# First table staged in the node-row buffer, loads split and reordered, store landings awaited behind the barriers

**Profile.** The page is one execution under the profiler, slowest core; times in us unless marked ns, Lnnn a source line. Parts: engine busy times, 40 slices in busy tenths (PEclk is TensorE's granted clock), DMA queues, the critical chain, the costliest instruction groups (busy, mean ns, idle before and its releaser), DMA issues.

```text
span 4082.7 us, 132241 instructions
## 1 busy us (share of the span) xinstructions
PE 3425.8 (84%) x44688; PEld 2652.2 (65%) x44688; DVE 2534.6 (62%) x7140; ACT 955.6 (23%) x2805; POOL 2968.6 (73%) x3149
## 2 busy tenths in 40 slices
PE   6888888888899999999867777777777888888885
PEld 5666666666677777777645555555555666666664
DVE  4666665666666666666445656566565677767765
ACT  2222222222223233323221111111111222222222
POOL 4777777777777777777557777777777777777773
PEclk8999999999999999999889999989989899999997
DMA  6333333333343444444323333333333344343342
GB/s 189 88 88 88 87 88 87 88 87 88 88 112 107 118 119 111 111 118 115 96 72 86 86 85 87 86 86 86 86 86 87 108 110 107 100 110 106 101 109 68
DMA packets 323338, 400.72 MB, mean 98 GB/s; under 512 B 100507, under 2 KB 263855, under 8 KB 323007
## 3 DMA queue, kind: packets, MB, share of 16 engines
q0 software_dynamic: 151376, 260.30, 24.0%
q1 hardware_dynamic: 170992, 139.14, 11.9%
q10 hardware_dynamic: 894, 0.33, 0.0%
HBM read 315.02 MB, written 82.80 MB: 97 GB/s over the span
## 4 chain that ended last, share of the span: by engine, by line
POOL 42%; issue 26%; PE 21%; DMA 4%; DVE 4%; ACT 1%; POOLq 1%; ACTq 0%; DVEq 0%; SPq 0%
POOL work L613 42%; PE ps L680 8%; PE ps L641 4%; DMA work<-table,work 3%; PE ps L686 2%; PE ps L984 2%; PE ps L974 1%; PE ps L627 1%; PE ps L981 1%; PE ps L986 1%; DVE work L764 1%; DVE work L760 1%; DMA table<-work 1%; PE ps L629 1%; DVE work L785 1%
## 5 line engine op out<-in xcount | busy, mean ns | idle before, releaser
L613 POOL DMA_INDIRECT work<-table,work x3126 | 2955.1, 945 | 1018.4 <-issue 932.1
L680 PE MATMUL ps<-work 128*48 128x96 f32 (+3 forms) x31260 | 1570.1, 255 | 552.8 <-DVE work L764 543.5
L680 PEld LDWEIGHTS ps<-work 128*48 128x48 f32 x31260 | 1492.8, 130 | 756.4 <-issue 634.0
L785 DVE SCALAR_TENSOR_TENSOR work<-ps,dst_win,y_all 128x192 f32<-128x192 f32 x3126 | 1085.2, 410 | 406.2 <-PE ps L641 391.0
L641 PE MATMUL ps<-w2s,work 100*128 100x192 f32 (+1 forms) x6256 | 983.5, 349 | 1.1 <-ACT work L635 1.1
L641 PEld LDWEIGHTS ps<-w2s,work 100*128 100x128 f32 (+1 forms) x6256 | 756.4, 192 | 349.7 <-issue 346.0
L759 DVE TENSOR_TENSOR work<-ps,work 128x256 f32<-128x256 f32 (+1 forms) x782 | 329.7, 422 | 979.2 <-DMA work<-table,work 978.6
L724 ACT ACTIVATE work<-ps 128x224 f32<-128x224 f32 x782 | 278.7, 356 | 2045.1 <-PE ps L686 1979.2
L686 PE MATMUL ps<-work 112*48 112x224 f32 x3120 | 581.8, 373 | 0.0
L635 ACT ACTIVATE work<-ps 100x512 f32<-100x512 f32 (+1 forms) x782 | 382.2, 489 | 213.0 <-PE ps L627 179.2
L764 DVE TENSOR_TENSOR work<-ps,work 128x384 f32<-128x384 f32 (+1 forms) x782 | 428.6, 548 | 0.0
(11 more groups left out here) (114 smaller groups left out, 942.8 us busy)
## 6 DMA issues: line engine op xcount, KB each, us to landing
acc<-work SPq DMA_DIRECT2D x1564, 42.0 KB
work<-table,work POOLq DMA_INDIRECT x3126
work<-acc SPq DMA_DIRECT2D x32, 672.0 KB
attr_sb<-attr SPq DMA_DIRECT2D x392, 24.0 KB
attr_sb<-attr SPq DMA_DIRECT2D x392, 16.0 KB
table<-work POOLq DMA_DIRECT2D x16, 240.0 KB, 5.9
x_all<-x_rows SPq DMA_DIRECT2D x16, 240.0 KB
table<-work SPq DMA_DIRECT2D x16, 240.0 KB
```

The source lines that it names most:

```text
L613: pool.indirect_dma_start(gath[:, QT * j + q, :], None, table[l], bass.IndirectOffsetOnAxis(ap=src_i[:, j // 2, QT * (j % 2) + q:QT * (j % ...
L680: ins = nc.tensor.matmul(ps_acc[h * HALF:h * HALF + WIN, c:c + w], onehot[:, b, q, a * WIN:(a + 1) * WIN], m, start=q == 0 and c == 0, sto ...
L785: v.scalar_tensor_tensor(onehot[:, b, q, :].rearrange("p (a w) -> p a w", a=4), ps_iota[b].unsqueeze(1).to_broadcast([P, 4, WIN]), dst_win ...
```

**Timings so far.**

| | before |
|---|---|
| median of 3 runs | 4086.11 us |
| profiled execution, its own time | 4084.62 us |
| its span in the trace | 4082.7 us |
| GpSimd busy | 2968.6 us (73%) |
| TensorE busy | 3425.8 us (84%) |
| VectorE busy | 2534.6 us (62%) |
| ScalarE busy | 955.6 us (23%) |
| bytes moved by DMA | 400.72 MB, mean 98 GB/s |

**Task.**

```python
h0, h1 = _fctp_scalar_attr(x0, x1, z, W_l1_0, W_l1_1)      # the table
h = silu(edge_features @ W_fc1 / sqrt(NEF))
w = h @ W_fc2 / sqrt(RN)
e0, e1 = h0[edge_src], h1[edge_src]                         # the gather
m0a = w0 * e0 * y0
m0b = w3 * einsum('eui,ei->eu', e1, y1) / sqrt(3.0)
m1a = (w1 * e0)[:, :, None] * y1[:, None, :]
m1b = w2[:, :, None] * (e1 * y0[:, :, None])
ns = segment_sum(concatenate([m0a, m0b], axis=1), edge_dst, N) * inv
nv = segment_sum(concatenate([m1a, m1b], axis=1), edge_dst, N) * inv
...
x = layernorm(x + layer0(x, ...))
x = layernorm(x + layer1(x, ...))     # same shape, plus cos(angle) * sc + sin(angle) * conv
```

**Modification.**

- The first table's chunks are written into x_all, each at its own place, instead of 4 staging buffers; ScalarE no longer waits for a store to land before it takes a chunk.
- Of y and src only the first 16 and 32 tiles are loaded in the setup. The rest (y 3.2 MB, src 0.8 MB) and the zeros for the tails of acc (0.9 MB) are issued on SyncE's queue after the barrier, behind the first attribute loads; VectorE and ScalarE await them after the first four quads, SyncE awaits the zeros before its third attribute load.
- Layer 0's first matrices are loaded ahead of x and awaited alone; layer 1's, and the node weights, come at the end of the setup's loads. VectorE awaits and scales them after the first quad of layer 0.
- dst_pt is loaded behind the second part of x, z on ScalarE's queue; TensorE's broadcast of the window bases comes after chunk 3 instead of 5.
- GpSimd waits for the table stores' landing after the barrier (both layers), ahead of its gathers; SyncE awaits its stores only at the end of layer 1, and the barrier behind layer 1 is gone.

The general program gets the same waits; that part of the diff is left out here.

```diff
         src_g = carve(g_, [P, QT]).bitcast(I32)
         gflush = carve(g_, [P, QT, ACC])
 
-        TB = 4
         p_ = [0]
         xt_a0 = carve(p_, [P, TILES * P])
         xt_b0 = carve(p_, [CH * V0, NC * P])
-        tab0 = carve(p_, [P, TB, CH, FEAT])
         dst_i = carve(p_, [P, T]).bitcast(I32)
         later = carve(p_, [P, T])
...
         def act_setup(act):
 
-            for l, L in enumerate(layers):
-                act.dma_start(lin1r[l][0:S0, :], L["lin1"][0]).then_inc(lin1_loaded, 16)
-                act.dma_start(lin1r[l][S0:P, :], L["lin1"][1][0:2 * V0, 0:2 * V0]).then_inc(lin1_loaded, 16)
-                act.dma_start(lin1b[l][:, :], L["lin1"][1]).then_inc(lin1_loaded, 16)
-            for l, L in enumerate(layers):
-                for r in range(2):
-                    act.dma_start(w1s[l][r * V0:r * V0 + L["nef"], :], L["w1"]).then_inc(w_loaded, 16)
-                for r in range(l + 1):
-                    act.dma_start(w2s[l][r * HALF:r * HALF + L["hid"], :], L["w2"]).then_inc(w_loaded, 16)
+            L = layers[0]
+            act.dma_start(lin1r[0][0:S0, :], L["lin1"][0]).then_inc(lin1_loaded, 16)
+            act.dma_start(lin1r[0][S0:P, :], L["lin1"][1][0:2 * V0, 0:2 * V0]).then_inc(lin1_loaded, 16)
+            act.dma_start(z_all[:, :], t["z"]).then_inc(z_loaded, 16)
+            fc_weights(act, 0)
+
+        def fc_weights(eng, l):
+            L = layers[l]
+            for r in range(2):
+                eng.dma_start(w1s[l][r * V0:r * V0 + L["nef"], :], L["w1"]).then_inc(fc_loaded, 16)
+            for r in range(l + 1):
+                eng.dma_start(w2s[l][r * HALF:r * HALF + L["hid"], :], L["w2"]).then_inc(fc_loaded, 16)
 
...
         NODE_WEIGHTS = [w for l in range(2) for w in node_weights(l)]
-        W_LOADED = 16 * (7 + len(NODE_WEIGHTS))
+        NODE_WEIGHTS += [(lin1r[1][0:S0, :], layers[1]["lin1"][0]),
+                         (lin1r[1][S0:P, :], layers[1]["lin1"][1][0:2 * V0, 0:2 * V0]),
+                         (lin1b[1][:, :], layers[1]["lin1"][1])]
+        SRC_FIRST, Y_FIRST = 4 * GT, 4 * QT
         X_PARTS = ((0, 2), (2, 7), (7, NC))
 
         def setup_sp(sp):
+            sp.dma_start(lin1b[0][:, :], layers[0]["lin1"][1]).then_inc(lin1_loaded, 16)
             for n, (c0, c1) in enumerate(X_PARTS):
                 cols = slice(c0 * CH * P, min(c1 * CH, TILES) * P)
                 sp.dma_start(xt_a0[:, cols], t["x_t"][0:P, cols]).then_inc(x_loaded[n], 16)
...
-                    sp.dma_start(xt_b0[0:V0, (NC - 1) * P:NC * P], t["x_t"][P:FEAT, full:full + P]).then_inc(xb_loaded, 16)
-                    sp.dma_start(z_all[:, :], t["z"]).then_inc(z_loaded, 16)
+                    sp.dma_start(xt_b0[0:V0, (NC - 1) * P:NC * P], t["x_t"][P:FEAT, full:full + P]
+                                 ).then_inc(xb_loaded, 16)
+                elif n == 1:
                     sp.dma_start(dst_i, t["dst_pt"]).then_inc(dst_loaded, 16)
-            sp.dma_start(src_all[:, :], t["src_pt"]).then_inc(src_loaded, 16)
-            sp.dma_start(y_all[:, :, :], t["y"]).then_inc(y_loaded, 16)
+            sp.dma_start(src_all[:, 0:SRC_FIRST], t["src_pt"][:, 0:SRC_FIRST]).then_inc(src_loaded, 16)
+            sp.dma_start(y_all[:, 0:Y_FIRST, :], t["y"][:, 0:Y_FIRST, :]).then_inc(y_loaded, 16)
+            fc_weights(sp, 1)
+            sp.wait_ge(zeros_set, 1)
+            for l in range(2):
+                sp.dma_start(table[l][NPAD - P:NPAD, :], zeros[:, 0:FEAT]).then_inc(tails_zeroed, 16)
             for to, source in NODE_WEIGHTS:
-                sp.dma_start(to, source).then_inc(w_loaded, 16)
-            sp.wait_ge(zeros_set, 1)
+                sp.dma_start(to, source).then_inc(node_loaded, 16)
+
+        def late_loads(sp):
+
+            sp.dma_start(y_all[:, Y_FIRST:T, :], t["y"][:, Y_FIRST:T, :]).then_inc(y_rest, 16)
+            sp.dma_start(src_all[:, SRC_FIRST:T], t["src_pt"][:, SRC_FIRST:T]).then_inc(src_rest, 16)
             for l in range(2):
                 sp.dma_start(acc[l][NPAD - 2 * P:NPAD, :].rearrange("(n p) m -> p n m", p=P),
                              zeros[:, :].unsqueeze(1).to_broadcast([P, 2, ACC])).then_inc(zeroed[l], 16)
-                sp.dma_start(table[l][NPAD - P:NPAD, :], zeros[:, 0:FEAT]).then_inc(zeroed[l], 16)
-            for l in range(2):
-                sp.wait_ge(zeroed[l], 32)
...
+        def lin1_scales(l):
+            v.tensor_scalar(lin1a[l][0:S0, 0:S0], lin1r[l][0:S0, :], S0 ** -0.5, None, mult)
+            v.tensor_scalar(lin1a[l][S0:P, S0:P], lin1r[l][S0:P, :], V0 ** -0.5, None, mult)
+            return scale(lin1b[l][:, :], V0 ** -0.5)
...
-            dve.wait_ge(lin1_loaded, 16 * 6)
-            for l in range(2):
-                v.tensor_scalar(lin1a[l][0:S0, 0:S0], lin1r[l][0:S0, :], S0 ** -0.5, None, mult)
-                v.tensor_scalar(lin1a[l][S0:P, S0:P], lin1r[l][S0:P, :], V0 ** -0.5, None, mult)
-                ins = scale(lin1b[l][:, :], V0 ** -0.5)
-            ins.then_inc(lin1_ready, 1)
+            dve.wait_ge(lin1_loaded, 16 * 3)
+            lin1_scales(0).then_inc(lin1_ready, 1)
             v.memset(zeros[:, :], 0.0).then_inc(zeros_set, 1)
+            v.memset(lin3s[1][0:S0, 0:FEAT], 0.0)
+            v.memset(lin3s[1][S0:P, FEAT:2 * FEAT + 1], 0.0)
...
-            v.memset(lin3s[1][S0:P, FEAT:2 * FEAT + 1], 0.0)
-            dve.wait_ge(w_loaded, W_LOADED)
+            dve.wait_ge(fc_loaded, 16 * 7)
             for l, L in enumerate(layers):
                 link(scale(w2s[l][:, :], L["w2_scale"]))
-                scale(w2s[l][:, WCOL - V0:WCOL], 3.0 ** -0.5)
+                ins = scale(w2s[l][:, WCOL - V0:WCOL], 3.0 ** -0.5)
+            ins.then_inc(w_ready, 1)
+
+        def dve_node_weights(dve):
+
+            dve.wait_ge(node_loaded, 16 * len(NODE_WEIGHTS))
+            lin1_scales(1)
+            for l, L in enumerate(layers):
                 scale(lin3s[l][S0:P, 0:FEAT], L["sc_scale"] * S0 ** -0.5)
                 scale(scvs[l][:, :], L["sc_scale"] * V0 ** -0.5)
                 at = L["at"]
                 scale(lin2s[l][:, :, 0:FEAT], L["conv_scale"] * BLK ** -0.5)
-                ins = scale(lin3s[l][0:S0, at:at + FEAT], L["conv_scale"] * BLK ** -0.5)
+                scale(lin3s[l][0:S0, at:at + FEAT], L["conv_scale"] * BLK ** -0.5)
             scale(lin2s[1][:, :, FEAT:FEAT + 1], 0.1 * BLK ** -0.5)
-            scale(lin3s[1][0:S0, 2 * FEAT:2 * FEAT + 1], 0.1 * BLK ** -0.5).then_inc(w_ready, 1)
+            scale(lin3s[1][0:S0, 2 * FEAT:2 * FEAT + 1], 0.1 * BLK ** -0.5)
...
                 wait(pe, tab_copied, c - TAB_BANKS + 1)
                 table_mm(ps[:, 3 + c % TAB_BANKS, :], xt_a0[:, c * CH * P:(c * CH + tiles_of(c)) * P],
                          xt_b0[:, c * P:(c + 1) * P], 0, tiles_of(c)).then_inc(tab_mm, 1)
-                if c == 5:
+                if c == 3:
                     pe_bases(pe)
             pe_limits(pe)
             pe_limit(pe)
@@ -547,9 +571,8 @@
             act.wait_ge(z_loaded, 16)
             for c in range(NC):
                 act.wait_ge(tab_mm, c + 1)
-                wait(act, tab_stored[c % TB], 16 * (c // TB))
                 for i in range(tiles_of(c)):
-                    ins = nc.scalar.activation(tab0[:, c % TB, i, :],
+                    ins = nc.scalar.activation(x_all[:, c * CH + i, :],
                                                ps[:, 3 + c % TAB_BANKS, i * FEAT:(i + 1) * FEAT], ACT.Copy,
                                                scale=z_all[:, c * CH + i:c * CH + i + 1])
                 ins.then_inc(tab_copied, 1)
@@ -560,9 +583,15 @@
                 pool.wait_ge(tab_copied, c + 1)
                 settle(pool)
                 pool.dma_start(table[0].rearrange("(n p) f -> p n f", p=P)[:, c * CH:c * CH + n, :],
-                               tab0[:, c % TB, 0:n, :]).then_inc(tab_stored[c % TB], 16)
-            for b in range(TB):
-                pool.wait_ge(tab_stored[b], 16 * len(range(b, NC, TB)))
+                               x_all[:, c * CH:c * CH + n, :]).then_inc(tab_stored, 16)
+
+        def table_ready(pool, l):
+
+            if l == 0:
+                pool.wait_ge(tab_stored, 16 * NC)
+                pool.wait_ge(tails_zeroed, 32)
+            else:
+                pool.wait_ge(nodes[0].stored, 16 * NC)
...
             for g in range(2):
                 attr_load(g, g)
+            if l == 0:
+                late_loads(sp)
+                for z in zeroed:
+                    sp.wait_ge(z, 16)
             sp.wait_ge(s.fc1, 2)
             settle(sp)
...
             s = edges[l]
+            table_ready(pool, l)
 
             def step(it, j):
...
                         act.wait_ge(s.gathered[j - 1 + q], 16 * QT * (it + 1))
                     rows_copy(g, j // 2)
-            quads(act, step, hook)
+
+            def early(j):
+                if l == 0 and j == QT - 1:
+                    act.wait_ge(src_rest, 16)
+            quads(act, step, hook, early)
```

(43 more changed lines are left out.)

**Outcome.** Change in run time: -0.39%.

| | before | changed |
|---|---|---|
| median, 7 runs each | 4082.39 us (4078.47 to 4089.49) | 4067.33 us (4064.36 to 4071.17) |
| profiled execution, its own time | 4084.62 us | 4064.36 us |
| its span | 4082.7 us | 4062.5 us |
| first gather of layer 0 starts | 53.33 us | 37.50 us |
| from the first gather of layer 0 to the first of layer 1 | 2014.87 us | 2014.10 us |

The changed kernel is faster: ratio 0.9961, 95% interval 0.9952 to 0.9971, that is 16 us (12 to 20). In the two traces 15.83 of the 20.2 us between the spans lie ahead of the first gather.

The account below looks back on a forecast made before the run. GpSimd's 3126 gathers pace the kernel, so time saved ahead of them, where transfers are the limit, comes off the end: 15 + 2 + 1 + 0.5 - 1 = 17.5 us, giving 4068.5 us, range 4062 to 4077.

Parts of the forecast that it names:

- The table lands near 35 us instead of 49.84: 15 us: Setup: without the buffer wait and with 4.9 MB put behind the setup, the first table lands 15 us earlier.
- ScalarE's 17 chunks: Setup: 17 chunks at 0.97 us from about 13 us on end near 30, stores issued by 31.
- The bytes' reckoning: Setup transfers: about 10.2 MB are left ahead of the stream, 34 us at 302 GB/s.
- Barrier and index copy run under the landing: 2 us: From table landing to first gather: 3.5 us shrink to about 1.5, saving 2 us more.
- 1 us at the layer boundary: Between layers: with the barrier under the last table store's landing, 1 us is saved.
- 0.5 us at the end: End of the kernel: dropping the last barrier saves 0.5 us.
- The late loads cost 1 us: After the setup: late loads share transfers with the table's last stores and the first gathers, costing 1 us.
- The scaling of the node weights, absorbed: VectorE, first quads: some 4 us of scaling cost nothing, since gathers run up to three quads ahead.
- The slower outcome: First quads: late loads and delayed scaling stall some 25 us against 17 saved, 4094 us; chance of slower 0.02.

**Why the prediction was right, and which step of it missed.**

The main cause of the measured gain is that the first table is in DRAM 15.5 us earlier, near 34.3 us instead of 49.84, so that the stream of 3126 gathers, which paces the kernel at 1.25 us apiece, starts at 37.50 us instead of 53.33. At the 801st gather the changed kernel was still 15.76 us ahead (1037.46 instead of 1053.22). Two parts of the change bring this. With the loads moved and reordered and the four staging buffers kept, the first gather came forward by 9.56 us; with staging in x_all alone, by 4.35 us; with both, by 15.83, 1.9 us more than the two added. What the bytes are worth was seen directly: putting 3.2 MB back ahead of the barrier cost 7.0 to 7.3 us at each of three places. Beside the staging, moving and reordering the loads brought 11.5 us (48.98 to 37.50); what is left of that behind the 7 us is not split up. It holds 1.7 MB more that were moved, the scaling of the node weights, which stood ahead of the flag, and the new order of the loads (none of these was tried alone), and the 0.3 us of the wait moved behind the barrier.

Point by point, by the terms of the predicted sum of 17.5 us:

- *The table lands near 35 us instead of 49.84: 15 us.* Right: it landed near 34.3, 15.5 us earlier. Two reckonings stood behind the 35 us, the bytes (10.2 MB at 302 GB/s, 34 us) and ScalarE's 17 chunks, which were to end near 30 with the last store issued by 31. They lie so close that the number does not tell which one was the limit. The trace shows the second ending last: ScalarE evacuated from 13.17 to 29.02 with one wait of 1.26 us, for TensorE behind the window bases, and the last store was issued at 30.10 and landed 4.2 us later. The bytes' reckoning was rough besides: 302 GB/s is a mean over 50 us with waits in it, and in single stretches of 10 us the same transfers ran at 197 and 385 GB/s.
- *Barrier and index copy run under the landing: 2 us.* This step missed; it brought 0.3 us. From the landing to the first gather it was 3.5 us before and still 3.2 after, as GpSimd's drain, its first instruction in the barrier, did not end before its stores had landed. With the wait for the landing put back ahead of the barrier, the first gather moved by 0.3 us only.
- *1 us at the layer boundary, 0.5 us at the end.* Nearly right: from the last table store's issue to layer 1's first gather 2.92 us instead of 3.62, so 0.7 us; from the last row operation to the end 2.96 us instead of 3.46, so 0.5 (0.3 against the changed kernel with the barrier behind layer 1 put back).
- *The late loads cost 1 us.* They cost the first quad more, its products came 12.7 us behind the first gather instead of 8.2, but the gathers did not wait for it: the 801st came 999.96 us behind the first instead of 999.89, so at most 0.1 us.
- *The scaling of the node weights, absorbed.* Right: it took 3.2 us on VectorE (51.83 to 55.05), and no gather was delayed. The slower outcome, a stall of the first quads larger than the saving, needed the late loads or this to reach the gathers; neither did.

So the missed 2 us were made up in part by a landing 0.5 us earlier than reckoned and by a cost of 1 us that was not paid: 15.8 ahead of the first gather, 0.7 at the layer boundary and 0.5 at the end, less 0.1, are 16.9 us. The medians differ by 15.1 us, the ratio allows 12 to 20. The profiled spans differ by 3.3 us more than the 16.9; the times from the first gather of layer 1 to the end lay between 2010.9 and 2021.1 us in the eight profiled executions, so this is not put down to the change. That the forecast of 4068.5 us lies 1.2 us from the measured median is in part luck: its sum was 2.4 us more than the medians' difference, and it was taken from a median of 4086.11 us over three executions, which over seven was 4082.39.

The Trainium skill, page DMA: Bandwidth & Descriptors, section Queues, rings and completion order, says that each DMA engine takes turns between the queues it has work for, a packet at a time. By that rule a load on one queue slows a transfer on another, and this the runs show: GpSimd's 80 KB store on its own queue took 10.2 us instead of 4.2 when SyncE's queue held 3.2 MB, and the second part of x (960 KB) on SyncE's queue took 15.7 us instead of 8.0 when y was on ScalarE's. That the turns go by packets none of these figures shows.

**What to carry to other kernels.**

Where a steady stream paces the kernel, cost a change of the prologue by the start of that stream, and count all bytes that are issued ahead of the barrier, on whichever queue: a load that nobody awaits there still delays the store that everybody awaits. Remove the buffer wait and the bytes together: of the 15.8 us, the buffers' removal alone brought 4.4, the moved loads alone 9.6, and in each case another wait then stood last, for weights queued behind the bytes or for the stores' landings. And before a landing is moved behind a barrier, look at how long the issuing engine's drain in that barrier lasts: for GpSimd it covered the landing anyway.

**What the runs showed of the hardware.**

- GpSimd's drain in a barrier ended when its own stores had landed, about 0.8 us behind the last: 4.96 us in the changed kernel (landing near 34.3, end 35.06), 4.56 us with y on ScalarE's queue (landing near 41.6, end 42.37) and 10.97 us with y last on SyncE's (landing near 41.6, end 42.41), the landings taken as issue plus the listed 4.2, 3.8 and 10.2 us. With the landing awaited first it took 1.47 us.
- SyncE's issue of a 20 KB load took 0.42 us at best and 1.0 us on the mean of twelve (12.26 us) behind a 3.2 MB load in its queue, so that the issuing engine itself came late to the barrier. The slow issues outlasted the load: it had landed near 27.3, and they ended at 37.2, shortly before the table's last store landed near 38.8. Why they are slow was not tried.
- SyncE's drain did not wait for its own load: with 3.2 MB issued last on its queue, at 31.29, the barrier was passed at 42.4, and the load is listed with 11.8 us, so it landed near 43.1.
- In their fastest stretches of 10 us, loads and stores together moved 385 to 407 GB/s in the two kernels, and 435 GB/s with y early on SyncE's queue. The Trainium skill, page DMA: Bandwidth & Descriptors, section Where 436 GB/s comes from, gives about 358 GB/s, half of what a memory stack shared by two cores has, as what binds transfers between DRAM and the core, and 435 as the ceiling of the fabric. Here one core worked alone, and these stretches, which mix reads and writes, went above the first and up to the second; for this case the measurement decides.
